# Cross-attention of a decoder layer: where in a slot of 16 beats the value products, the logits and the turn of the maxima stand

**Profile.** The page is one execution under the profiler, slowest core; times in us unless marked ns, Lnnn a source line. Parts: engine busy times, 40 slices in busy tenths (PEclk is TensorE's granted clock), DMA queues, the critical chain, the costliest instruction groups (busy, mean ns, idle before and its releaser), DMA issues.

```text
span 1204.5 us, 25109 instructions
## 1 busy us (share of the span) xinstructions
PE 1158.1 (96%) x9483; PEld 893.8 (74%) x9483; DVE 811.9 (67%) x1498; ACT 584.2 (49%) x962; POOL 547.8 (45%) x444
## 2 busy tenths in 40 slices
PE   6999999999899999999999999999999988999997
PEld 5788888887778888878878878778788766444443
DVE  8677666667566566565665666666665588787885
ACT  4223222326255445444454444454444567588784
POOL 5021121015355665675665675775665331333330
PEclk9999999999999999999999999999999999999999
DMA  6222323425633344344343353352442686122111
GB/s 197 84 85 89 118 76 106 149 83 172 163 105 81 84 124 109 78 131 104 80 134 93 79 139 81 86 154 60 102 134 49 178 231 192 62 67 70 61 70 44
DMA packets 75252, 129.46 MB, mean 107 GB/s; under 512 B 18352, under 2 KB 34868, under 8 KB 75139
## 3 DMA queue, kind: packets, MB, share of 16 engines
q1 hardware_dynamic: 62739, 104.28, 31.0%
q0 software_dynamic: 12416, 23.96, 6.1%
q10 hardware_dynamic: 8, 0.00, 0.0%
HBM read 68.96 MB, written 11.22 MB: 67 GB/s over the span
## 4 chain that ended last, share of the span: by engine, by line
PE 85%; DVE 8%; ACT 2%; issue 1%; SPq 1%; DMA 1%; ACTq 0%; DVEq 0%; POOL 0%
PE xa_psR L2086 28%; PE sa_psR L61 16%; PE xa_psO L2143 8%; PE xa_psM L2119 7%; PE xa_psS L2100 6%; PE sa_psE L759 4%; PE xa_psM L1251 4%; PE xa_psO L1269 3%; DVE xa_m_part L1906 3%; PE xa_psS L1251 2%; DVE sa_et L511 1%; PE sa_psO L776 1%; PE xa_psR L2029 1%; PE xa_psO L2153 1%; DVE xa_k_space L1137 1%
## 5 line engine op out<-in xcount | busy, mean ns | idle before, releaser
L1906 DVE TENSOR_REDUCE xa_m_part<-xa_psM 112x1 f32<-112x376 f32 x512 | 266.2, 544 | 217.2 <-PE xa_psM L2119 214.5
L1809 ACT ACTIVATE space<-xa_psS 125x448 f32<-125x448 f32 x384 | 208.4, 544 | 171.6 <-PE xa_psS L2100 169.5
L1663 POOL TENSOR_TENSOR xa_sum_space<-xa_sum_space,space 125x896 f32<-125x896 f32 x112 | 238.5, 2130 | 97.0 <-ACT space L1809 92.6
L2119 PE MATMUL xa_psM<-xa_k,xa_q 104*112 104x376 f32 x512 | 159.9, 351 | 4.8 <-DVE xa_m_part L1906 2.5
L2100 PE MATMUL xa_psS<-xa_q,xa_k 104*125 104x224 f32 x768 | 145.7, 271 | 2.1 <-ACT space L1809 2.0
L2100 PEld LDWEIGHTS xa_psS<-xa_q,xa_k 104*125 104x125 f32 x768 | 137.4, 187 | 5.2 <-ACT space L1809 3.2
L2119 PEld LDWEIGHTS xa_psM<-xa_k,xa_q 104*112 104x112 f32 x512 | 87.1, 175 | 24.9 <-DVE xa_m_part L1906 8.6
L2143 PE MATMUL xa_psO<-space,cv 125*32 125x224 f32 x1536 | 94.8, 359 | 0.9 <-ACT space L1809 0.9
L1646 POOL TENSOR_SCALAR xa_oT_hi<-xa_o_f 128x224 fp32r<-128x224 f32 x32 | 25.3, 791 | 153.9 <-DVE xa_o_f L1922 153.9
L2086 PE MATMUL xa_psR<-xa_cT_hi,w_lo 128*128 128x376 f32 x256 | 90.9, 355 | 0.0
L2086 PE MATMUL xa_psR<-xa_cT_lo,w_hi 128*128 128x376 f32 x256 | 86.3, 337 | 0.0
(11 more groups left out here) (223 smaller groups left out, 2655.2 us busy)
## 6 DMA issues: line engine op xcount, KB each, us to landing
xa_k<-xa_k_st SPq DMA_DIRECT2D x378, 94.0 KB, 2.2
xa_q<-xa_q_st SPq DMA_DIRECT2D x192, 56.0 KB, 2.0
cv<-in_L_ffn_w_gate_dram SPq DMA_DIRECT2D x14, 512.0 KB, 4.9
cv<-in_ctx_dram POOLq DMA_DIRECT2D x7, 1000.0 KB, 12.6
cv<-in_L_ffn_w_down_dram SPq DMA_DIRECT2D x10, 512.0 KB, 7.1
cv<-in_L_ffn_w_up_dram SPq DMA_DIRECT2D x9, 512.0 KB, 6.1
sa_x_raw<-in_x_dram SPq DMA_DIRECT2D x8, 448.0 KB, 7.4
sa_rows<-in_x_dram SPq DMA_DIRECT2D x8, 448.0 KB, 4.0
```

The source lines that it names most:

```text
L1663: nc.gpsimd.tensor_tensor(p_sum[:], before, tile, ALU.add).then_inc(p_summed, 1)
L1809: nc.scalar.activation(pT[:, (s + i) % 2, j], psS[0:KB, (HG * i + j) % EXP_BANKS, 0:2 * N], ACT.Exp).then_inc(exp_done, 1)
L1906: V.tensor_reduce(m_part[:, t, jj, seg:seg + 1], psM[0:T, seg, 0:SEG], AX.X, ALU.max).then_inc(mx_read, 1)
L2119: M.matmul(psM[0:T, seg, 0:SEG], q4[0:ROWS, g, jj, t * T:(t + 1) * T], k4[0:ROWS, g % 2, jj, seg * SEG:(seg + 1) * SEG], start=True, stop= ...
```

**Old kernel.**

| what | value |
|---|---|
| time, median of 3 | 1209.41 us |
| span of the profiled execution | 1204.5 us |
| busy: TensorE, VectorE, ScalarE, GpSimd | 96%, 67%, 49%, 45% |
| granted TensorE clock in every slice | 9 tenths or more |
| window 400 to 800 us, cross-attention: TensorE busy | 99.4% to 99.5% |
| L2143 TensorE value products, whole kernel | x1536, 94.8 us |
| L2119 TensorE maxima waiting for VectorE's reduction L1906 | 11.1 us in 31 places |
| L1809 ScalarE exponential | x384, mean 544 ns |
| L1747 ScalarE copy of the turned maxima into `q4` | x32, mean 906 ns |
| L1906 VectorE maxima reduction | x512, mean 544 ns |
| L1919 VectorE reciprocal of the denominators | x32, mean 1554 ns |
| L1663 GpSimd sum of exponentials, one tile | 2.13 us |

**Computes.**

```python
q = x_q @ w_q
k, v = jnp.split(x_kv @ w_kv, 2, axis=-1)
logits = jnp.einsum('bhqd,bhkd->bhqk', q, k) * SCALE + bias      # bias: (query - key) * w_rel[head]
attn = jax.nn.softmax(logits, axis=-1)
out = jnp.einsum('bhqk,bhkd->bhqd', attn, v)
return out.reshape(B, Tq, EMBED_DIM) @ w_proj                    # after the heads are joined
```

**Change tried.** The logits of a slot leave beats 8 and 9 free and take beats 10 to 13 for the last four units. The value products of the first two pairs of tiles run back to back in beat 9 instead of in beats 5 and 9. Those of the third pair move from beat 13 into beat 3 of the next slot, with the denominators right behind them (beat 2 before). The join and the turn of the maxima, with the copy behind the turn, come one beat later. In the first slot of a batch Xa and Xb (turns of x) and Y0 (output projection of the batch before) change places. After the last slot the third burst stands by itself. No instruction of arithmetic is added or removed.

```diff
-    unit_at = [(k // HG, k % HG) if k < UNITS else None for k in range(BEATS)]
-    attend_at = {5: 0, 9: 1, 13: 2}
-    DENOMINATORS_AT = 2
-    TURN_AT = 12
+    UNIT_BEATS = (0, 1, 2, 3, 4, 5, 6, 7, 10, 11, 12, 13)
+    unit_at = [divmod(UNIT_BEATS.index(k), HG) if k in UNIT_BEATS else None for k in range(BEATS)]
+    FIRST_VALUES_AT = 9
+    LAST_VALUES_AT = 3
+    TURN_AT = 13
...
-        {0: "K2a", 3: "K2b", 6: "Y0", 9: "Xa", 10: "Xb", 11: "Y1"},
+        {0: "K2a", 3: "K2b", 6: "Xa", 7: "Xb", 8: "Y0", 11: "Y1"},
...
-                        if k == DENOMINATORS_AT and (b, s) != (0, 0):
+                        if k == LAST_VALUES_AT and (b, s) != (0, 0):
                             divide(*((b, s - 1) if s > 0 else (b - 1, NG - 1)))
...
-                        if k in attend_at:
-                            attend(b, s, attend_at[k])
-                        if k == DENOMINATORS_AT and 0 < NG * b + s <= NG * (B - 1):
-                            denominators(*((b, s - 1) if s > 0 else (b - 1, NG - 1)))
+                        if k == LAST_VALUES_AT and (b, s) != (0, 0):
+                            before = (b, s - 1) if s > 0 else (b - 1, NG - 1)
+                            attend(*before, NB - 1)
+                            if before[0] < B - 1:
+                                denominators(*before)
+                        if k == FIRST_VALUES_AT:
+                            for i in range(NB - 1):
+                                attend(b, s, i)
                         if part := part_at(b, s, k):
                             do(*part)
+            attend(B - 1, NG - 1, NB - 1)
```

**Effect.** The edit cost 0.61% of the run time.

| kernel | median, us | runs | ratio to before, 95% interval |
|---|---|---|---|
| before | 1209.67 | 6 | |
| after | 1216.65 | 6 (1213.30 to 1219.08) | 1.0061 [1.0045, 1.0077] |

The change makes the kernel 7 us slower. The profiled execution of after has a span of 1217.5 us; its own time is 1219.08 us.

A forecast was written before the change was run, and what follows sets the result against it. The prediction took TensorE to bound the kernel where the change acts. Savings of 12.6 and 14 us, less 6 and 6 us given back, made 15 us saved: 1194.5 us, between 1184 and 1205.

The forecast's parts named there:

- The bound: Where the change acts, TensorE is busy over 99% of the time at full clock, so only what it is spared counts.
- The edges of the bursts: Value-product bursts cost 0.21 us each besides their work; four per slot become two, 12.6 us saved including the last batch.
- The turn of the maxima: TensorE idles 17.6 us in 29 places for the joined maxima; a beat later, 14 us of it is saved.
- The first slot of a batch: Behind the turn TensorE has some 1.5 us of work, ScalarE about 2.3; 0.8 us lost in eight slots, 6 us.
- VectorE behind its reciprocal: Beats 7 and 8: two maxima halves each, no pause behind the reciprocal; TensorE's 11 us of waits grow by 6.
- The way named as the strongest to end slower: GpSimd's last two sums 1 us late for beat 3's denominators in 28 slots, VectorE waits doubled: near 1214 us.

**Why the prediction was wrong.**

The main cause of the measured time is the last batch, which took 99.4 us in the profile instead of 84.7. Its value products, doubled there because the denominators are products beside them, run in bursts of 64 and 32 in the new order. During a burst VectorE and ScalarE run out of work, and then TensorE waits for them. In the middle batches TensorE has next to no waits; in the last one it had waits already before (busy 76.3 of 84.7 us), as VectorE and ScalarE also carry the rounding of the feed-forward weights. With the new order in all batches but the last the kernel took 1200.4 us, 9.4 us faster than before; with the value products alone spread again in the last batch 1206.4 us; with them bunched but the logits and the turn on their old beats 8.6 us more than before.

- **The bound.** The prediction said that TensorE is busy over 99% of the time where the change acts, so that only what TensorE is spared counts. This is the step that failed. It held in the windows from 400 to 900 us. The change acts in the last batch too, and there the trace of before had TensorE busy 76.3 of 84.7 us, VectorE 65.2 and ScalarE 57.7. The prediction's only term for that batch by itself was a saving of 0.8 us on the edges of bursts; the batch lost 14.8 us in the profile.
- **The edges of the bursts, predicted to save 12.6 us.** Right in kind, and the size was too small. The prediction took 0.42 us per slot from an entry and an exit of 0.10 us each in two bursts. In batches 1 to 6 the bursts with their entries and exits took 3.98 us per slot before and 3.32 after, 0.66 us less, since two bursts run as one also save 0.13 us in between. The Trainium skill, TensorEngine Tiling (Array Packing), section "Key Properties", states that changing the tiling mode drains TensorE. The trace agrees in that the loss sits at each change between products of 128 by 32 and full ones, and is gone inside the merged burst.
- **The turn of the maxima, predicted to save 14 us.** Mis-sized. The 17.6 us in 29 places, which the prediction took for idle time of TensorE, add TensorE's weight loads (11.8 us in 18 places) to its products (5.8 us in 11), which wait for the same event. Summed over all 32 turns, the distance from the start before to the start of the turn, less what the product before takes in a stream of its kind, was 9.0 us and is 2.0 us after the change: 7 us, of which 4.5 in batches 1 to 6.
- **The first slot of a batch, predicted to give back 0.8 us each, 6 us in eight.** Right: there TensorE waits behind the turn for ScalarE's copy. The first maxima product starts 0.84 us late in each of batches 1 to 6, 1.3 us in batch 0 and 0.1 us in the last, 6.4 us in all. Before it was not late in any of them.
- **VectorE behind its reciprocal, predicted to make the waits for its reductions grow by 6 us.** The number came out by luck: the waits grew from 11.1 to 16.8 us, but 5.3 of these 5.7 us are in the last batch (5.0 to 10.3), where the bursts make them. In batches 1 to 6 the maxima products other than the first behind a turn are late by only some 0.3 us more per batch, 2 us in six.
- **Not foreseen: the context load.** GpSimd issues its second piece behind the sums of the first slot, which now end later, since the last exponentials do. It is issued 7.0 us behind the turn of the maxima instead of 5.4, and the turns of the context lose 0.8 us per batch, 4.8 us in six.
- **The way named as the strongest to end slower,** the last sums of GpSimd coming too late for the denominators, did not happen: no list of waits has TensorE waiting for `p_sum` after the change. Its price was wrong too: 1 us in each of 28 slots on top of 1194.5 us is over 1222 us, not 1214.
- **The clock.** How much of the 14.8 us it bears is open. In the last batch 20.5 us ran at 1.2 instead of 2.4 GHz, before 3.4 us. Waits of TensorE stand at or ahead of each fall: it fell at 973.5, 987.2, 1000.8 and 1014.5 us, and waits of 1.81, 1.78, 1.43 and 1.84 us ended at 973.6, 985.2, 998.9 and 1012.7 us (the first and the third for VectorE's reduction, the second for the packed keys, the fourth for ScalarE's copy behind the turn). TensorE stood still for 8.1 us more than before and was busy for 6.7 us more with the same products, so the clock can bear up to about 7 us. Single runs point the same way without showing which is the cause: of 19 runs of the kernel before, the three with a mean clock of 0.998 took 1204.7 to 1207.1 us, the three with 0.992 took 1211.8 to 1212.9 us. With filler products that nothing reads, 13.7 us ran at the half clock and the median stayed where it was (1.0072 to before, against 1.0061), but the 32 fillers take 7.4 us of TensorE by an estimate from the 0.23 us of such a product. With the bursts spread, also 13.7 us ran at the half clock and the kernel was 10 us faster than with the whole change; 6.8 us less at the half clock can account for 3.4 us of that. So the bunching costs something besides the clock, and what the clock costs by itself is not shown.

Two things more stay open. How much of the loss each burst bears, the one of 64 or the one of 32, was not tried. Nor was the length of the bursts told apart from their place: in the kernel with spread bursts they stand in beats 5, 9 and 15, and bunched in beat 9 and in beat 3 of the next slot.

**What to carry to other kernels.**

Before a reordering is costed for all repetitions of a loop, look at the busy shares in its first and last rounds too: here one round of eight, with other work beside it, turned a gain of 9 us into a loss of 7. Bunching TensorE's products saved edges where TensorE was busy throughout, and starved VectorE and ScalarE where it already waited for them, so use each order where it pays. Moving an issue of a large load earlier is not free either: ask what small transfer it will then run beside.

**What the runs showed of the hardware that was not expected.**

A large load issued earlier delayed small transfers of another queue. The packing of the keys landed in 2.1 to 2.2 us in one stretch of the changed kernel, and in up to 7.7 us with the second piece of the context load moved ahead; the kernel became 29 us slower than with the change alone. Merging two bursts of products of 128 by 32 saved more than the 0.20 us of an entry and an exit: 0.33 us, as two bursts of 16 took 1.78 us to the products behind them and one of 32 took 1.65. And idle rows of TensorE's products and of its weight loads for one releaser can be the same wait twice: 17.6 us listed were 9.0 us by the starts of the products.
